# A four-layer graph network: five block pairs in two ticks, and the last 102 pair turns moved among the third layer's products

## The chip, the cores and the metric

One core of a Trainium2 chip runs the whole kernel. The metric is the device time of one execution in microseconds; lower is better.

## What is computed

6250 nodes with 128 features and 100000 edges sorted by destination go through four graph layers; behind each stands `x = layernorm(x + layer(x))`. Cut to what the change touches:

```python
# second layer (L1): xn = node @ Wn ; f = ssp(edge @ We1 + be1) @ We2 + be2
agg = segment_sum(xn[dst] * f, src, N)               # summed at the SOURCE node
x   = layernorm(x + node + ssp(agg @ W2 + b2) @ W3 + b3)
# third layer (L2): graph convolution with degree norm and self loops
h   = x @ W.T
out = segment_sum(h[src] * dinv[src] * dinv[dst], dst, N) + dinv**2 * h + b
# fourth layer (L3): sum over the neighbours, then two dense products
h   = relu((segment_sum(x[src], dst, N) + x) @ W1 + b1) @ W2 + b2
```

## The kernel before

The 6250 nodes are 49 blocks of 128. Engines run their own instruction streams in order and meet at semaphores (`wait_ge`, `then_inc`).

**Second layer.** `plain_layer("cf", ...)` runs 208 ticks (`TICKS`), four groups of 128 edges each. GpSimd gathers 4 rows of messages with four indirect DMAs into a ring ten ticks deep (L2352), VectorE makes a 0/1 matrix (L1146), TensorE multiplies (L2279), VectorE adds the four results into the sums (L1083). When a set of up to four blocks has all its edges (`due`), `finish_second` takes it through a chain over nine ticks: transpose, product with W2 (L2161), softplus on ScalarE, product with W3 (L2132), layer norm, transpose (L2127), product with the third layer's weight (L2132), and its rows in three bfloat16 parts on VectorE (L1162 to L1175). The last two sets, 11 and 12, are due at ticks 203 and 208, so ticks 208 to 217 finish them (`AFTER = 18` empty ticks are allowed for that).

**Block pairs.** The third and fourth layer are computed with a dense adjacency matrix. It is built beside the ticks of the second layer in 625 pieces (`PAIRS`), in this kernel called pairs, three to a tick from tick 5 on (`pairs_at`). One turn j has, on VectorE, three small operations that make the left side of pair j (L1119 twice, L1123); on ScalarE the copy of finished pair j-5 from PSUM (L1742) and then two Sign activations for pair j (L1752); on TensorE four 128x256 bfloat16 products of pair j-4 (L2256, L2257), for 25 pairs two small ones more (L2260). The pairs alternate between two PSUM banks. SyncE stores five pairs at a time to `adjacency` in HBM (L2511); its next instructions are the loads of the third layer.

**Third and fourth layer.** `dense_layers` runs 25 windows of two blocks for each layer (`NW = 25`). A window is 98 products of 128x384 bfloat16 on TensorE (L2226; the last window of a layer has 49), in PSUM banks 0 and 1 or 2 and 3; the adjacency columns come from HBM as two units per window into four buffers (L2523). Behind a window VectorE sums three parts (L1236), ScalarE and VectorE do the layer norm (L1759, L1252, L1764), and VectorE writes the parts for the fourth layer (L1272 to L1276). Before the first product TensorE waits that all 625 pairs are copied, and the loads wait that all are stored:

```python
e.wait_ge(pair_kept, PAIRS)                      # TensorE, dense_layers
for k in range(2):                               # SyncE, dense_moves
    e.wait_ge(pairs_out[k], 16 * len(range(k, A_CHUNKS, 2)))
e.wait_ge(plain_product, TICKS)
```

Of the kernel before, what the change touches and what calls it, by code (L numbers as in the profile page):

```python
# [6 lines left out]
ALU = mybir.AluOpType  # L7
# [3 lines left out]
P = 128  # L11
# [32 lines left out]
TICK_PAIRS = 3  # L44
# [44 lines left out]
assert -(-(PAIRS + KEEP_LAG) // TICK_PAIRS) + FIRST_PAIRS < TICKS + AFTER  # L89
# [93 lines left out]
def build_program(nc, A, out):  # L183
    with ExitStack() as ctx:
# [169 lines left out]
        edge_at, edge_src = part([P, BUCKETS]), part([P, BUCKETS])  # L354
# [5 lines left out]
        nplus = [part([P, GRP * P]) for _ in range(2)]  # L360
        message_at = taken[0]
# [14 lines left out]
        assert taken[0] <= message_at  # L376
# [16 lines left out]
        assert sign_at + PAIR_RING * (WN + 1) <= before_ring + RING * (D + 2)  # L393
# [8 lines left out]
        dense_sum = [part([P, 2, D]) for _ in range(2)]  # L402
        dense_res = [part([P, 2, D]) for _ in range(2)]
        dense_rest = part([P, 2, D])
# [6 lines left out]
        assert 2 * unit_words <= RING * (D + 2) and 2 * unit_words <= (NB + 1) * (D + 2)  # L411
# [104 lines left out]
        pair_bank = bank[3:5]  # L516
# [28 lines left out]
        def vector(e):  # L545
# [216 lines left out]
            def rest(dense):  # L762
# [349 lines left out]
                def pair_turns(tick):  # L1112
                    for j in pairs_at(tick):
# [12 lines left out]
                def plain_layer(layer, which, base, row, finish):  # L1126
                    added, hots, banks = None, plain_hots[layer], plain_banks[layer]
                    depth = len(hots)
                    for t in range(TICKS + depth + 1 + AFTER):
# [4 lines left out]
                        if layer == "cf" and dense:  # L1134
                            finish(done, added)
                            pairs = pair_turns(done)
# [17 lines left out]
                def finish_second(t, added):  # L1154
                    for n in due(t, 9):
# [4 lines left out]
                        if dense:  # L1160
                            for k, b in enumerate(blocks):
                                q = own(e.tensor_scalar(part_of(0, b, 0), bank[2][:, k * P:(k + 1) * P],  # L1162
                                                        inv_sqrt_deg[:, bass.ds(b, 1)], None, ALU.mult))
                            after(q)
                            for k, b in enumerate(blocks):
                                q = own(e.scalar_tensor_tensor(part_left[k],
                                                               bank[2][:, k * P:(k + 1) * P],
                                                               inv_sqrt_deg[:, bass.ds(b, 1)], part_of(0, b, 0),
                                                               ALU.mult, ALU.subtract))
# [6 lines left out]
                        else:  # L1176
                            for k, b in enumerate(blocks):
                                i = e.tensor_scalar(row_of(acc, b), bank[2][:, k * P:(k + 1) * P],
                                                    inv_sqrt_deg[:, bass.ds(b, 1)], None, ALU.mult)
# [3 lines left out]
                    for n in due(t, 5):  # L1183
# [4 lines left out]
                        for k, b in enumerate(blocks_of(1, n)):  # L1188
                            i = e.scalar_tensor_tensor(res[n % 4][:, k, :], row_of(x_sb, b), 2.0,
                                                       bank[2][:, k * P:(k + 1) * P], ALU.mult, ALU.add)  # L1190
# [307 lines left out]
        def scalar(e):  # L1498
# [61 lines left out]
            def rest(dense):  # L1560
# [175 lines left out]
                def pair_turn(j):  # L1736
                    n = j - KEEP_LAG
                    if n >= 0:
                        e.wait_ge(pair_done, n + 1)
                        if n // CHUNK > 1:  # L1740
                            e.wait_ge(pairs_out[n // CHUNK % 2], 16 * (n // CHUNK // 2))
                        e.copy(staged[n // CHUNK % 2][:, 2 * (n % CHUNK):2 * (n % CHUNK) + 2, :],  # L1742
                               pair_bank[n % 2][:, :].rearrange("p (k d) -> p k d", k=2)).then_inc(pair_kept, 1)
                    if j < PAIRS:
# [3 lines left out]
                        if j >= PAIR_RING:  # L1748
                            e.wait_ge(pair_done, j - PAIR_RING + 1)
                        for k in range(2):  # L1750
                            q = 2 * j + k
                            ins = e.activation(pair_sign[j % PAIR_RING][:, k, :], row_start[w % ROWS_DEEP][:, :], ACT.Sign,  # L1752
# [14 lines left out]
                def dense_layers():  # L1767
                    for w in range(NW):
                        dense_root(w)
# [25 lines left out]
                for t in range(TICKS + AFTER):  # L1795
                    for n in due(t, 8):
                        set_keep(n, third_buf, bank[0], n2_xturned, n2_third, n2_xkept)
# [94 lines left out]
        def tensor(e):  # L1892
# [60 lines left out]
            def rest(dense):  # L1953
# [183 lines left out]
                freed = {0: None, 2: None}  # L2137
# [6 lines left out]
                def finish_second(t):  # L2144
                    for n in due(t, 9):
                        e.wait_ge(n2_xkept, n + 1)
                        bank_free(2, n2_rows, n + 1)
                        set_times(n, bank[2], third_buf, gcn_w, n2_third)
                    for n in due(t, 8):
                        e.wait_ge(n2_x, 2 * n + 1)  # L2150
                        bank_free(0, n2_xkept, n + 1)
                        set_turn(n, bank[0], xb[n % 2], n2_xturned)
                    for n in due(t, 5):
                        e.wait_ge(n2_plus, n + 1)
                        bank_free(2, n2_res, n + 1)
                        set_times(n, bank[2], nplus, mats["L1_gnn_W3"], n2_second)
# [54 lines left out]
                def dense_layers():  # L2211
                    e.wait_ge(pair_kept, PAIRS)
                    for w in range(2 * NW):
                        layer, n = w // NW, w % NW
                        if w > 1:
                            e.wait_ge(dense_taken, w - 1)
                        for h in range(2):
                            u = 2 * w + h
                            e.wait_ge(unit_in[u % UNIT_BUFS], unit_value(u))
                            for at in range(UNIT_SB * h, min(UNIT_SB * (h + 1), NB)):  # L2220
# [8 lines left out]
                            ins.then_inc(units_done, 1)  # L2229
                    for step in range(3):  # L2230
# [13 lines left out]
                def pair_turns(tick):  # L2244
                    for j in pairs_at(tick):
# [6 lines left out]
                        if n > 1:  # L2252
                            e.wait_ge(pair_kept, n - 1)
                        for k in range(2):
                            to, signs = pair_bank[n % 2][:, k * WN:(k + 1) * WN], pair_sign[n % PAIR_RING]
# [8 lines left out]
                def plain_layer(layer, base, finish, fill=no_work):  # L2264
                    hots, banks = plain_hots[layer], plain_banks[layer]
                    depth = len(hots)
                    for n in range(TICKS + AFTER):
                        finish(n)
                        pairs = pair_turns(n) if layer == "cf" and dense else iter(())
# [27 lines left out]
                if dense:  # L2297
# [3 lines left out]
                    freed[2] = (bucket_steps, 11)  # L2301
# [168 lines left out]
        def sync(e):  # L2470
# [7 lines left out]
            def rest(dense):  # L2478
# [23 lines left out]
                def dense_moves():  # L2502
# [3 lines left out]
                    for c in range(A_CHUNKS):  # L2506
# [6 lines left out]
                    for k in range(2):  # L2513
                        e.wait_ge(pairs_out[k], 16 * len(range(k, A_CHUNKS, 2)))
                    e.wait_ge(plain_product, TICKS)
                    for u in range(2 * UNITS):
# [4 lines left out]
                        w, lo = u // 2 % NW, u % 2 * UNIT_SB  # L2521
                        n = min(UNIT_SB, NB - lo)
                        e.dma_start(units[u % UNIT_BUFS][:, 0:n, :].rearrange("p s d -> p (s d)"),  # L2523
                                    adjacency[w, :, lo * WN:(lo + n) * WN]).then_inc(unit_in[u % UNIT_BUFS], 16)
                    e.wait_ge(out_written, 16 * NW)
# [176 lines left out]
```

## Time and profile before

| | us |
|---|---|
| median of 3 runs (lowest, highest) | 3766.83 (3763.55, 3771.4) |
| the profiled execution's own time | 3763.53 |
| its span in the trace | 3761.7 |
| first gather of the second layer to its last product | 1812.3 to 2887 |
| from there to the first product of the third layer | 2887 to 2938.0 |
| third layer's products | 2938.0 to 3332.7 |
| fourth layer to the end | 3332.7 to 3761.7 |

The profiled execution took 3763.53 us, 1.8 us more than its span. PE is TensorE, DVE is VectorE, ACT is ScalarE, POOL is GpSimd, SP is SyncE; a q behind an engine means its sequencer.

### The profile page before, as it was taken

Reading aid. Unit: us, or ns where it says so; the run is one execution under the profiler, and the core shown is the slowest. Engines: PE = TensorE matmul, PEld = TensorE weight load, DVE = VectorE, ACT = ScalarE, POOL = GpSimd, SP = SyncE. Lnnn points to the kernel's source line nnn. Section 1 sums busy time; section 2 is a strip of 40 time slices with the busy share of each in tenths; the row PEclk is TensorE's granted clock in tenths of the full one; section 3 lists DMA queues with packets and bytes.
Section 4 is the critical chain, followed back from the end, with each engine's and each line's share of the span. In section 5 each row is a group of like instructions: output and inputs, shape, how many; then the busy total and the mean of one; then the engine's idle time right before and its main releaser. Section 6 shows DMA issues by size and latency. Waiting matters only on the chain.

```text
span 3761.7 us, 64419 instructions
## 1 busy us (share of the span) xinstructions
PE 2813.4 (75%) x18690; PEld 2125.6 (57%) x18791; DVE 2429.3 (65%) x9159; ACT 1853.3 (49%) x4465; POOL 1857.7 (49%) x1971
## 2 busy tenths in 40 slices
PE   7477777777777856666566666666665899999998
PEld 7355656566665646656445555555554455566665
DVE  5489998888888888999666667666666322221111
ACT  3066666666666741000278888888888111111111
POOL 0377777677766743333677777777774000000000
PEclk9789999999999969898788889888888899999999
DMA  2776666666656617999444444444443555555553
GB/s 59 132 174 156 158 156 147 142 153 147 148 142 153 155 35 249 329 324 321 133 132 126 133 134 136 133 136 125 133 134 111 218 197 200 206 212 197 200 197 137
DMA packets 429661, 621.44 MB, mean 165 GB/s; under 512 B 64854, under 2 KB 329358, under 8 KB 416505
## 3 DMA queue, kind: packets, MB, share of 16 engines
q1 hardware_dynamic: 282927, 403.18, 34.0%
q0 software_dynamic: 75296, 179.75, 18.7%
q10 hardware_dynamic: 71082, 34.28, 3.3%
q8 instruction: 160, 2.62, 0.3%
q14 instruction: 196, 1.61, 0.2%
HBM read 414.86 MB, written 202.10 MB: 164 GB/s over the span
## 4 chain that ended last, share of the span: by engine, by line
PE 35%; DVE 28%; issue 13%; ACT 12%; DMA 6%; POOL 3%; DVEq 2%; ACTq 1%; SPq 0%; another core or an unknown queue 0%; POOLq 0%
PE bank L2226 21%; ACT arena L1752 6%; DVE acc L943 4%; DMA message_table<-arena 4%; DVE arena L1347 3%; PE bank L2279 2%; POOL arena L2352 2%; ACT arena L1742 2%; DVE arena L588 2%; PE bank L2256 2%; PE bank L2317 2%; DVE acc L1083 2%; DVE arena L839 2%; PE bank L2257 2%; DVE arena L587 2%
## 5 line engine op out<-in xcount | busy, mean ns | idle before, releaser
L2352 POOL DMA_INDIRECT arena<-gat_table,pick x832 | 866.7, 1042 | 343.8 <-issue 244.8
L2352 POOL DMA_INDIRECT arena<-message_table,pick x832 | 815.7, 980 | 256.3 <-issue 247.9
L1752 ACT ACTIVATE arena<-arena 128x257 bf16<-128x257 f32 x1250 | 580.2, 525 | 5.2 <-DMA arena<-row_starts 5.2
L2279 PE MATMUL bank<-arena 128*128 128x128 f32 x1664 | 359.7, 316 | 128.2 <-issue 73.1
L1083 DVE TENSOR_TENSOR acc<-acc,bank 128x128 f32 x832 | 237.1, 285 | 335.1 <-PE bank L2279 301.9
L1236 DVE TENSOR_REDUCE arena<-bank 128x128 f32<-128x384 f32 x98 | 50.2, 553 | 579.9 <-PE bank L2226 579.9
L1742 ACT CAST arena<-bank 128x512 bf16<-128x512 f32 x625 | 368.1, 589 | 105.8 <-PE bank L2257 70.7
L2226 PE MATMUL bank<-arena 128*128 128x384 bf16 x2401 | 403.6, 327 | 7.8 <-DMA arena<-adjacency 7.8
L2226 PE MATMUL bank<-arena,acc 128*128 128x384 bf16 x2401 | 401.1, 325 | 0.0
L2279 PEld LDWEIGHTS bank<-arena 128*128 128x128 f32 x1664 | 289.6, 226 | 166.1 <-issue 98.3
L2121 PE MATMUL bank<-arena 128*128 x1664 | 257.5, 311 | 122.9 <-DVE arena L1347 100.4
L2226 PEld LDWEIGHTS bank<-arena 128*128 128x128 bf16 x2401 | 235.4, 98 | 163.6 <-issue 10.3
L2226 PEld LDWEIGHTS bank<-arena,acc 128*128 128x128 bf16 x2401 | 233.7, 97 | 154.8
L943 DVE SCALAR_TENSOR_TENSOR acc<-acc,arena,bank 128x129 f32 x832 | 286.6, 344 | 51.4 <-issue 22.5
L2121 PEld LDWEIGHTS bank<-arena 128*128 128x128 f32 x1664 | 229.8, 218 | 150.3 <-issue 150.0
L1759 ACT ACTIVATE rstd<-moments,eps_col 128x2 f32<-128x2 f32 (+1 forms) x50 | 14.8, 296 | 594.9 <-DVE moments L1246 594.9
L2033 PE MATMUL bank<-w_L_gnn_We,arena 128*128 128x128 f32 x1568 | 291.7, 309 | 0.0
L2256 PE MATMUL bank<-arena,pick 128*128 128x256 bf16 x624 | 178.9, 306 | 147.0 <-ACT arena L1742 102.2
L2256 PE MATMUL bank<-arena,local 128*128 128x256 bf16 x626 | 183.5, 311 | 136.4 <-ACT arena L1742 95.9
L1612 ACT ACTIVATE arena<-bank,c_L_gnn_be 128x512 f32<-128x512 f32 x196 | 135.2, 690 | 302.5 <-PE bank L2041 300.2
L2023 PEld LDWEIGHTS bank<-arena 128*128 128x128 f32 x1664 | 237.4, 212 | 78.6 <-issue 64.8
L1600 ACT ACTIVATE arena<-arena 128x128 f32<-128x128 f32 x832 | 264.0, 390 | 23.1 <-DVE arena L926 23.0
(369 smaller groups left out, 5725.2 us busy)
## 6 DMA issues: line engine op xcount, KB each, us to landing
adjacency<-arena SPq DMA_DIRECT2D x125, 640.0 KB
message_table<-arena POOLq DMA_DIRECT2D x208, 256.0 KB, 5.3
filter_table<-arena SPq DMA_DIRECT2D x196, 256.0 KB, 3.5
arena<-adjacency SPq DMA_DIRECT2D x25, 1600.0 KB
acc<-adjacency SPq DMA_DIRECT2D x25, 1600.0 KB
arena<-adjacency SPq DMA_DIRECT2D x25, 1536.0 KB
acc<-adjacency SPq DMA_DIRECT2D x25, 1536.0 KB
xt<-edge_cols SPq DMA_DIRECT2D x131, 256.0 KB
```

The lines of the kernel that those rows point to most:

```text
L943: e.scalar_tensor_tensor(a, a, small["scale"][:, g % 2, q + s:q + s + 1], sum_place(t, s), ALU.mult, ALU.add).then_inc(summed, 1)
L1083: e.tensor_tensor(a, a, banks[t % len(banks)][:, s * P:(s + 1) * P], ALU.add).then_inc(sums, 1)
L1600: ins = e.activation(hot[t % 3][:, s, :], hot[t % 3][:, s, :], ACT.Copy, scale=weight[:, s:s + 1])
L1742: e.copy(staged[n // CHUNK % 2][:, 2 * (n % CHUNK):2 * (n % CHUNK) + 2, :], pair_bank[n % 2][:, :].rearrange("p (k d) -> p k d", k=2)).the ...
L1752: ins = e.activation(pair_sign[j % PAIR_RING][:, k, :], row_start[w % ROWS_DEEP][:, :], ACT.Sign, scale=-1.0, bias=edge_at[:, q:q + 1])
L2023: ins = e.matmul(sum_place(t, s), hot[t % 3][:, s, :], gathered[:, slot(t, s), 0:D + 1], start=True, stop=True)
L2033: ins = e.matmul(bank[1][:, s * P:(s + 1) * P], magn[u % 2][:, s * P:(s + 1) * P], mats["L1_gnn_We2"][:, :], start=False, stop=True)
L2121: ins = e.matmul(spread_bank(n)[:, s * P:(s + 1) * P], hot_n[n % HN][:, s * P:(s + 1) * P], xn[:, bass.ds(b, 1), :].rearrange("p o d -> p ...
L2226: ins = e.matmul(bank[2 * (w % 2) + k][:, 0:3 * D], units[u % UNIT_BUFS][:, at - UNIT_SB * h, k * P:(k + 1) * P], node_parts[layer][:, at, ...
L2256: e.matmul(to, pair_src[n % PAIR_RING][:, 0, k, :], signs[:, k, 0:WN], start=True, stop=False)
L2279: ins = e.matmul(banks[n % depth][:, s * P:(s + 1) * P], hots[n % depth][:, s, :], gathered[:, slot(n, s, DEPTH[layer]), 0:D], start=True, ...
L2352: e.indirect_dma_start(out=dst, out_offset=None, in_=table, in_offset=bass.IndirectOffsetOnAxis(ap=index, axis=0)).then_inc(done, 16)
```

## The change

Five things, all on the path of sorted edges:

- Ticks 5 to 207 take two and three pair turns alternately (2.5 on average instead of 3), ticks 208 to 217 two each. That makes 508 turns before tick 208 (`EARLY`) and 528 in all (`DONE`); before, all turns were over after tick 214.
- The remaining 102 turns go into the first 18 windows of the third layer, five or six to a window: on TensorE one pair behind every seventh or eighth pair of products, on ScalarE and VectorE ahead of the window's own work.
- Pairs rotate through three PSUM banks (2, 3, 4) in the second layer and banks 4, 5, 6 in the third; the chain of `finish_second` has two banks (0 and 1) instead of three.
- SyncE stores a window's pieces and loads the unit of the window after next in turn. The third layer starts when pair 523 is copied, not 625; a unit waits only for the pieces of its own window.
- Buffers move (`edge_at`, `edge_src`, the dense layers' small buffers, a second set of Sign buffers).

```diff
+def pairs_by(tick):
+    return sum(2 + t % 2 for t in range(FIRST_PAIRS, min(tick, TICKS))) + 2 * max(min(tick, TICKS + 10) - TICKS, 0)
+
 def pairs_at(tick):
-    first = TICK_PAIRS * (tick - FIRST_PAIRS)
-    return range(max(first, 0), max(min(first + TICK_PAIRS, PAIRS + KEEP_LAG), 0))
+    return range(pairs_by(tick), pairs_by(tick + 1))
+
+EARLY = pairs_by(TICKS)
+DONE = pairs_by(TICKS + AFTER)
+LATE = DONE - PAIR_LAG
+LATE_KEPT = DONE - KEEP_LAG
+
+def late_by(w):
+    return DONE + -(-(PAIRS + KEEP_LAG - DONE) * min(w, LATE_WINDOWS) // LATE_WINDOWS)
+
+def late_pairs(w):
+    return range(late_by(w), late_by(w + 1))
...
-        pair_bank = bank[3:5]
+        pair_bank = bank[2:5]
+        def bank_of_pair(n):
+            return pair_bank[n % 3] if n < LATE else bank[4 + n % 3]
...
 # VectorE, dense_layers
+                        run(pair_turns(late_pairs(w)))
                         dense_part(w)
...
 # ScalarE, dense_layers
                     for w in range(NW):
+                        for j in late_pairs(w):
+                            pair_turn(j)
...
                         dense_root(w)
...
 # TensorE, finish_second: times(n2_third), times(n2_second) on bank 0, both transposes and n2_first on bank 1
-                        if n:
-                            e.wait_ge(n2_plus, n)
+                        bank_free(1, n2_plus, n + 1)
...
 # TensorE, dense_layers
-                    e.wait_ge(pair_kept, PAIRS)
+                    e.wait_ge(pair_kept, LATE_KEPT)
                     for w in range(2 * NW):
                         layer, n = w // NW, w % NW
+                        pairs = pair_turns(late_pairs(w) if layer == 0 else ())
+                        every = NB // (len(late_pairs(w)) + 1)
...
+                                if at % every == every - 1 and at < NB - 1 and at not in (UNIT_SB - 1,):
+                                    next(pairs, None)
...
 # TensorE, pair_turns
-                        if n > 1:
-                            e.wait_ge(pair_kept, n - 1)
+                        if n >= len(pair_bank):
+                            e.wait_ge(pair_kept, n - len(pair_bank) + 1)
...
 # SyncE, dense_moves (blocks_out stores five pairs, unit loads one unit)
+                    for stage in range(-2, NW):
+                        kept = (EARLY, DONE)[stage + 2] if stage < 0 else late_by(stage + 1)
+                        while stored < min((kept - KEEP_LAG) // CHUNK, A_CHUNKS):
+                            blocks_out(next(chunks))
+                            stored += 1
+                        if stage == -1:
+                            for u in range(UNIT_BUFS):
+                                unit(u)
+                        if stage >= 0:
+                            for u in (2 * stage + UNIT_BUFS, 2 * stage + UNIT_BUFS + 1):
+                                unit(u)
```

What stands on TensorE where the third layer begins, before the change: the last pairs, the last set's transpose (L2127) and product (L2132), and then whole windows.

```order
L2256 MATMUL bank<-arena,local 128x256
L2257 MATMUL bank<-arena,local 128x256
L2260 MATMUL bank<-r_L_gnn_att_src 128x128
L2127 MATMUL bank<-ident,arena 128x128 x2
L2132 MATMUL bank<-gcn_w,arena 128x128 x2
L2226 MATMUL bank<-arena 128x384 x98
L2226 MATMUL bank<-arena,acc 128x384 x98
```

And after it (L2168 is the product that was L2132, L2265 that was L2226, L2298 and L2299 those that were L2256 and L2257):

```order
L2168 MATMUL bank<-gcn_w,arena 128x128 x2
L2298 MATMUL bank<-arena,local 128x256
L2299 MATMUL bank<-arena,local 128x256
L2298 MATMUL bank<-arena,local 128x256
L2299 MATMUL bank<-arena,local 128x256
...
L2265 MATMUL bank<-arena 128x384 x14
L2298 MATMUL bank<-arena,local 128x256
L2299 MATMUL bank<-arena,local 128x256
L2298 MATMUL bank<-arena,local 128x256
L2299 MATMUL bank<-arena,local 128x256
L2265 MATMUL bank<-arena 128x384 x14
```

Two pairs still stand between the last set's product and the first window, and every 14 products of a window are followed by one pair's four.

On SyncE, at the same place, before the change the last nine stores and then loads alone:

```order
L2511 DMA adjacency<-arena 128x2560 x9
L2523 DMA arena<-adjacency 128x6400
L2523 DMA arena<-adjacency 128x6144
L2523 DMA acc<-adjacency 128x6400
L2523 DMA acc<-adjacency 128x6144
```

After it (L2554 the store, L2571 the load) the store of pairs 515 to 519 is the last ahead of the four first loads, and each later couple of loads stands behind one or two stores:

```order
L2554 DMA adjacency<-arena 128x2560 x3
L2571 DMA arena<-adjacency 128x6400
L2571 DMA arena<-adjacency 128x6144
L2571 DMA acc<-adjacency 128x6400
L2571 DMA acc<-adjacency 128x6144
L2554 DMA adjacency<-arena 128x2560
...
L2571 DMA arena<-adjacency 128x6400
L2571 DMA arena<-adjacency 128x6144
```

## Rows read from the trace of the kernel before

**Rows 1.** The page, 40 slices of the span: TensorE's busy tenths, its granted clock.

```profile
PE   7477777777777856666566666666665899999998
...
PEclk9789999999999969898788889888888899999999
```

**Rows 2.** Four stretches: engines' busy us (instructions), PEclk, DMA share, GB/s.

```profile
1812.00:2887.00 1075.00, 677.81 (x4434) 539.58 (x4434) 713.25 (x3200) 866.80 (x2038) 815.68 (x832) 0.85 0.41 128
2887.00:2938.00 51.00, 22.61 (x111) 13.01 (x110) 24.70 (x106) 31.58 (x78) 0.00 (x0) 0.64 0.27 104
2938.00:3333.00 395.00, 394.96 (x2403) 234.35 (x2404) 91.72 (x296) 51.55 (x144) 0.00 (x0) 0.99 0.57 209
3333.00:3762.00 429.00, 418.38 (x2598) 262.03 (x2595) 66.78 (x242) 56.43 (x153) 0.00 (x0) 0.99 0.52 186
```

**Rows 3.** The gathers, second layer: ns min/median/max, starts; idle before (us, times).

```profile
L2352 POOL DMA_INDIRECT arena<-message_table,pick x832: 943/947/4310, 1812.3 to 2880.4; - x167
...
  issue: 247.9, 813
  PE bank L2279: 5.5, 18
...
  PE bank L2279: 14.3, 3
```

**Rows 4.** Waits of the second layer: us in total, times, longest.

```profile
DVE acc L1083 <- PE bank L2279: 301.1, 138, 7.0
...
PE bank L2256 <- ACT arena L1742: 186.0, 201, 6.2
```

**Rows 5.** Timeline near tick 207 (start, us): two gathers, one pair's four products.

```profile
2879.18 0.95 POOL L2352 DMA_INDIRECT arena<-message_table,pick  x1 [0.30 <-issue]
...
2880.10 0.27 PE L2256 MATMUL bank<-arena,pick 128*128 128x256 bf16 x1
...
2880.43 0.95 POOL L2352 DMA_INDIRECT arena<-message_table,pick  x1 [0.30 <-issue]
...
2880.54 0.39 PE L2279 MATMUL bank<-arena 128*128 128x128 f32 x2
```

**Rows 6.** L2226 alone, 300 us of each dense layer: PE (count), PEld, PEclk, DMA, GB/s.

```profile
3000.00:3300.00 300.00, 300.00 (x1837) 178.47 (x1836) 1.00 0.56 202
3400.00:3700.00 300.00, 289.41 (x1730) 169.12 (x1728) 1.00 0.55 197
```

**Rows 7.** Timeline at the start of a third-layer window.

```profile
3068.31 9.47 PE L2226 MATMUL bank<-arena 128*128 128x384 bf16 x57
...
3068.58 1.02 DVE L1236 TENSOR_REDUCE arena<-bank 128x128 f32<-128x384 f32 x2 [9.84 <-PE bank L2226]
...
3073.01 0.48 ACT L1764 ACTIVATE arena<-arena,shift,rstd 128x128 bf16<-128x128 f32 x1
...
3074.31 0.43 DVE L1276 TENSOR_TENSOR arena<-arena 128x256 bf16<-128x256 f32 x1
```

**Rows 8.** Timeline of the second layer's end, VectorE's sum and one pair; ScalarE.

```profile
2888.65 0.28 DVE L1083 TENSOR_TENSOR acc<-acc,bank 128x128 f32 x1
...
2888.98 0.41 DVE L1119 TENSOR_SCALAR local<-r_L_gnn_att_src,arena 128x128 bf16<-128x128 bf16 x2
2889.43 0.23 DVE L1123 TENSOR_SCALAR local<-local 128x256 bf16<-128x256 bf16 x1
...
2910.21 0.57 ACT L1742 CAST arena<-bank 128x512 bf16<-128x512 f32 x1
...
2911.49 0.57 ACT L1742 CAST arena<-bank 128x512 bf16<-128x512 f32 x1
...
2921.74 0.30 ACT L1704 ACTIVATE rstd<-moments,eps_col 128x2 f32<-128x2 f32 x1 [5.04 <-DVE moments L1103]
...
2928.61 0.38 ACT L1734 COPY arena<-bank 128x256 f32<-128x256 f32 x1
```

**Rows 9.** Timeline of the hand-over to the third layer.

```profile
2928.74 0.32 SPq L2511 DMA_DIRECT2D adjacency<-arena  x1
...
2931.68 0.79 SPq L2523 DMA_DIRECT2D arena<-adjacency  x2
...
2933.59 0.28 DVE L1175 TENSOR_TENSOR arena<-w_L_gnn_We,arena 128x128 f32 x1
...
2938.04 1.44 PE L2226 MATMUL bank<-arena 128*128 128x384 bf16 x4 [7.78 <-DMA arena<-adjacency]
```

More of the change, by code:

```diff
@@ L43 @@
 FIRST_PAIRS = 5
-TICK_PAIRS = 3
+LATE_WINDOWS = 18
 PAIR_LAG = 4
@@ L360, in build_program @@
         nplus = [part([P, GRP * P]) for _ in range(2)]
+        edge_at, edge_src = part([P, BUCKETS]), part([P, BUCKETS])
         message_at = taken[0]
@@ L401, in build_program @@
         node_parts.append(part([P, NB, 3 * D], BF16))
-        dense_sum = [part([P, 2, D]) for _ in range(2)]
-        dense_res = [part([P, 2, D]) for _ in range(2)]
-        dense_rest = part([P, 2, D])
+        dense_sum, dense_res = ([t[:, k * 2 * D:(k + 1) * 2 * D].rearrange("p (k d) -> p k d", k=2) for k in range(2)] for t in xt)
+        dense_rest = local[1][:, 0:2 * D].rearrange("p (k d) -> p k d", k=2)
         dense_turned = [part([P, 2 * D]) for _ in range(2)]
@@ L1110, in set_shift, with pair_turns @@
                                            ).then_inc(shifted, 1)
-                def pair_turns(tick):
-                    for j in pairs_at(tick):
+                def pair_turns(pairs):
+                    for j in pairs:
                         if j < PAIRS:
@@ L1161, in finish_second @@
                             for k, b in enumerate(blocks):
-                                q = own(e.tensor_scalar(part_of(0, b, 0), bank[2][:, k * P:(k + 1) * P],
+                                q = own(e.tensor_scalar(part_of(0, b, 0), bank[0][:, k * P:(k + 1) * P],
                                                         inv_sqrt_deg[:, bass.ds(b, 1)], None, ALU.mult))
@@ L1189, in finish_second @@
                             i = e.scalar_tensor_tensor(res[n % 4][:, k, :], row_of(x_sb, b), 2.0,
-                                                       bank[2][:, k * P:(k + 1) * P], ALU.mult, ALU.add)
+                                                       bank[0][:, k * P:(k + 1) * P], ALU.mult, ALU.add)
                         i.then_inc(n2_res, 1)
@@ L1768, in dense_layers @@
                     for w in range(NW):
+                        for j in late_pairs(w):
+                            pair_turn(j)
+                        if w == LATE_WINDOWS:
+                            for k in range(2):
+                                e.wait_ge(pairs_out[k], 16 * len(range(k, A_CHUNKS, 2)))
                         dense_root(w)
@@ L2242, in busy_work, with pair_turns @@
                         e.matmul(bank[0][:, :], ones_b[:, :], hot_n[0][:, 0:2 * P].bitcast(BF16), start=True, stop=True)
-                def pair_turns(tick):
-                    for j in pairs_at(tick):
+                def pair_turns(pairs):
+                    for j in pairs:
                         n = j - PAIR_LAG
@@ L2268, in plain_layer @@
                         finish(n)
-                        pairs = pair_turns(n) if layer == "cf" and dense else iter(())
+                        pairs = pair_turns(pairs_at(n)) if layer == "cf" and dense else iter(())
                         if n >= TICKS:
@@ L2505, in dense_moves, with blocks_out @@
                     per_window = A_CHUNKS // NW
-                    for c in range(A_CHUNKS):
+                    def blocks_out(c):
                         w, at = c // per_window, c % per_window * CHUNK * 2 * WN
@@ L2512, in dense_moves, with unit @@
                                     staged[c % 2][:, :, :].rearrange("p s d -> p (s d)")).then_inc(pairs_out[c % 2], 16)
[L2513 to L2516, printed above, removed]
+                    def unit(u):
+                        w, lo = u // 2 % NW, u % 2 * UNIT_SB
+                        n = min(UNIT_SB, NB - lo)
+                        if u == 0:
+                            e.wait_ge(plain_product, TICKS)
+                        if u == 1:
+                            e.wait_ge(pair_done, EARLY)
                         if u == 2:
@@ L2520, in dense_moves @@
                             e.wait_ge(units_done, u - UNIT_BUFS + 1)
-                        w, lo = u // 2 % NW, u % 2 * UNIT_SB
-                        n = min(UNIT_SB, NB - lo)
+                        if u < UNITS and u % 2 == 0:
+                            for k in range(2):
+                                e.wait_ge(pairs_out[k], 16 * len(range(k, per_window * (w + 1), 2)))
                         e.dma_start(units[u % UNIT_BUFS][:, 0:n, :].rearrange("p s d -> p (s d)"),
                                     adjacency[w, :, lo * WN:(lo + n) * WN]).then_inc(unit_in[u % UNIT_BUFS], 16)
+                    chunks = iter(range(A_CHUNKS))
+                    stored = 0
+                    for stage in range(-2, NW):
[9 more added lines that the diff above has]
+                                unit(u)
+                    for u in range(UNITS + UNIT_BUFS, 2 * UNITS):
+                        unit(u)
                     e.wait_ge(out_written, 16 * NW)
```

49 lines of the change are left out of this document (29 added, 20 removed).

## The prediction

> **What bounds the kernel now.** I read the slices first, then a table of four stretches, then each stretch for the engine that never waits in it. The slices show TensorE at five to seven tenths until about 2900 us and at nine from there on, with full clock [rows 1]. The table names two regimes and a gap between them [rows 2]. In the second layer (1812 to 2887) no engine is full: ScalarE 866.8 us of 1075, GpSimd 815.7, TensorE 677.8. From 2938 to 3333 TensorE is busy 394.96 us of 395.
>
> In the second layer the biggest busy time misleads. The gathers are the pace: 832 in a row from 1812.3 to 2880.4, 947 ns median, and of the idle time between them 247.9 us in 813 places is "issue" (0.30 us each), only 5.5 us a wait for TensorE [rows 3]. A gather starts every 1.25 us [rows 5], so 832 need 1040 us; they took 1069 (1812.3 to 2881.4), the other 28 us being gathers longer than the median (mean 815.7/832 = 980 ns, 33 ns more). VectorE waits 301 us for TensorE's products, TensorE's pairs 186 us for ScalarE's copies [rows 4], but these are engines that sit in one tick's loop behind the gathers, with a ring of ten ticks (51 us) ahead of them; the last product is out 6 us behind the last gather [rows 2, 3]. The pair turns therefore lie beside the gathers. They are on the path only at the end of the layer.
>
> In the third layer TensorE has nothing left: 1837 products in 300 us are 163.3 ns each at a granted clock of 1.00, the 2.4 GHz level [rows 6]; 384 columns at that level are 160.0. A window of 98 is 16.0 us.
>
> **The change part by part.**
>
> *Fewer turns in ticks 5 to 207.* Per tick ScalarE loses half a turn, 0.64 us at 1.28 us a turn (copy to copy, 2910.21 to 2911.49, [rows 8]). The gathers wait for 5.5 us in all, so this is worth nothing but what it does to the gathers' own length. Bounds: 0, and the 28 us above, if every gather fell to the median. I take 2 us, near the lower end: only a sixth of the pair work goes (508 turns before tick 208 instead of 609), and nothing in the rows says that it is what makes gathers long; the whole surplus times a sixth to a fifth would be 5 at most. The third PSUM bank lets TensorE run one turn further ahead of ScalarE; it cuts into the 186 us of waits [rows 4], which are covered by the same gathers. The last product may come 0.5 us earlier.
>
> The Trainium skill (GPSIMD Engine Reference, section 8, Key points) says that GpSimd shares its SBUF interfaces with VectorE, so that two-input or two-port VectorE instructions hold it up; fewer bfloat16 operations of the pairs would then shorten the gathers. By that rule the gain is some share of the long gathers' surplus; no row here tells how much of it belongs to the pairs.
>
> *The end of the second layer.* The last sum is out at 2888.9, the first product of the third layer starts at 2938.04: 49 us [rows 8, 9]. Two things run in it. Set 12 goes through its nine ticks, with root (L1704) at 2921.74, the last copy (L1734) at 2928.61 and its last row at 2933.9; and 21 turns end at 2928.7, then store, 2.9 us, then load, 6.4 us [rows 8, 9]. The second ends last. Now: ticks 208 to 211 carry two turns instead of three, and ScalarE's copies pace TensorE there, so root comes 4 x 1.28 = 5.1 us earlier, at 2916.6. But ticks 213 to 215, nearly empty of Signs before, now carry six turns (7.7 us) between root and last copy: 2916.6 + 0.5 (root) + 7.7 + 1.8 (four normalising activations) = 2926.6 instead of 2928.6. The rows then end at about 2932, pair 522 is copied at about 2931.5. The first load waits for pair 519, copied behind L1734 at about 2927.3; with issue and 6.4 us, and behind a store that takes 2.9 us alone, of which I count 1 to 2, it lands at 2935 to 2936.5. So the third layer starts at about 2935.5, 2.5 us earlier. Bounds: the rows alone (2932 and another 2 for a quicker chain: 8 us earlier), and 3 us later, if the chain's two banks instead of three (set 11's transpose must leave bank 1 before set 12's first product) and the wait of turn 508 for the last product cost a turn or two each.
>
> *The late pairs.* Pairs 524 to 624 are 101, each four products of 256 columns. Rows 5 have one such group between two others: 2880.10 to 2880.54, 0.44 us, or 110 ns a product; the same comes from the window's products, 256 columns 106.7 ns plus the 3.3 that a 384 one has over its columns. 101 x 0.44 = 44.4 us; four of these pairs are on the diagonal and add eight small products, 0.4 us. There is no gap on TensorE to put them in [rows 6]. That inserted work is paid in full the fourth layer shows: its windows already carry five other products with three waits among the 98, and there 1730 products fit into 300 us, 173.4 ns each, so 98 take 17.0 us, 1.0 more [rows 6]. Sum: **+44.8 us**, windows of 18.2 to 18.7 us.
>
> *Does a window wait for the turns?* ScalarE starts them when it has normalised the window before, 5.2 us after the boundary (3068.31 to 3073.5), VectorE 6.4 us after (3074.7) [rows 7]. TensorE's third place in a window comes after 21 pairs of products and two pairs, 6.9 + 0.9 = 7.8 us; it needs a bank that ScalarE's first turn frees at 5.8. The fifth, at about 13, needs VectorE's first turn (0.68 us, [rows 8]), ready at 7.1. Turns are five or six: 7.7 us of ScalarE beside the 51.55/25 = 2.1 us that it is busy in a window now. Margins 2 and 6 us: cost nothing; if that cover were gone, 1 to 2 us a window.
>
> *SyncE's queue.* The load of a window's first unit now stands behind one or two stores of the running window, the last at about 14 us into it. What is queued behind is needed 4 + 18 us later; two loads and a store, 3.8 MB, take 18 us at the stretch's 209 GB/s [rows 2], which is what the windows ask for today and not a limit. Nothing.
>
> **The sum.** The profiled execution took 3763.5. Gathers -2, last product -0.5, start -2.5, late pairs +44.8: **+39.8**, 3803.3. The median of the runs shown is 3766.8, 3.3 above the profiled one, which is as fast as the fastest (3763.55). Against the median the same sum is 3806.6. I give 3805, between.
>
> **The rivals.** A measurement of this kernel tells about 0.2% (7.5 us) from no change.
>
> *A, the forecast,* 0.73: 3805, own range 3797 to 3814.
>
> *B, the windows wait,* 0.09: ScalarE's or VectorE's turns come later than the place on TensorE that needs them, 1 to 2 us in each of 18 windows, 18 to 36 more: 3823 to 3841. For it: a margin of 2 us on one place; a long wait in one window also delays the window's own work. Against: the margins above, and one window's slack for the chain.
>
> *C, the gathers get much faster,* 0.10: with fewer pair instructions most of the 28 us of long gathers goes: 3780 to 3795. Against: VectorE's turns fall by a sixth, not to nothing. Even all of it, 28, with the start 8 us earlier leaves +9.
>
> *D, not slower: TensorE hides the late pairs,* 0.04: its weight loads are busy only 178.5 of 300 us [rows 6], and if the 300 us of products overlapped more than they seem, 404 short ones could slide into them. Then only the gains are left: 3805 - 45 = 3760 to 3762, within 0.2%. It decides if a pair costs less than 0.1 us in a window. Against: 384 columns need 160.0 of the 163.3 ns, so all windows together have 98 x 3.3 ns = 0.3 us of room each, and the fourth layer pays.
>
> [...]
>
> *E, faster,* 0.04: the ticks are not paced by the gathers but by ScalarE and TensorE, which the waits of rows 4 would suggest. Half a turn less in 203 ticks would be 130 us, cut by the gathers' own floor to 28; with 8 at the start and a part of D's that makes 3755 or less. It needs two things that the rows speak against.
>
> **Numbers.** Slower is A, B, C: 0.92; within 0.2%: 0.04; faster: 0.04. The range leaves out the upper half of B, the lower part of C, D and E: 3786 to 3822.
>
> **What the profile would show.** Gathers 1812 to 2879, with 1.25 us between starts: right about the pace; over 10 us less in all: C. First product of the third layer at 2933 to 2938. L2265 and the pairs between them without idle time, TensorE busy 100%, windows of 18.2 to 18.7 us for 18 windows and 16.0 behind them; the third layer 440 us instead of 395, the fourth as before. A wait of TensorE for ScalarE or VectorE inside the windows is B. A window of 16.0 to 16.3 with its pairs inside is D. The prediction would be wrong at its root if the second layer's ticks became shorter than four gathers at their old pace.

## The result, and the profile after

| | before | changed |
|---|---|---|
| median of 6 runs (lowest, highest), us | 3768.11 (3763.55, 3771.4) | 3807.16 (3805.14, 3816.8) |
| ratio of the runs, 95% interval | | 1.0108 [1.0095, 1.0121] |
| the profiled execution, its span | 3763.53, 3761.7 | 3812.99, 3811.2 |

The changed kernel is 1.1% slower, 36 to 46 us by the interval; 39.8 were forecast. The profiled execution lies 5.8 us above its median, so only stretches inside the traces are compared, and a second trace of the same kernel (e8 below, 3820.3 us span) is read beside it.

First the four stretches again, cut where the last product and the first window stand now (columns as in [rows 2]):

```profile
1812.00:2893.00 1081.00, 673.20 (x4014) 550.70 (x4014) 654.94 (x2897) 746.28 (x1737) 820.30 (x832) 0.79 0.38 115
2893.00:2942.00 49.00, 23.92 (x115) 14.69 (x113) 24.32 (x115) 34.75 (x87) 0.00 (x0) 0.64 0.27 97
2942.00:3386.00 444.00, 443.58 (x2836) 275.98 (x2837) 152.39 (x595) 182.70 (x441) 0.00 (x0) 0.99 0.60 221
3386.00:3811.00 425.00, 414.87 (x2577) 259.94 (x2575) 65.13 (x237) 55.06 (x149) 0.00 (x0) 0.99 0.52 185
```

In the second layer ScalarE has given up 120 us of its 866.8 and VectorE 58 of 713.25, and the stretch is no shorter. The third layer is 49 us longer in this cut, 433 more instructions on TensorE, all of it busy.

The gathers (columns as in [rows 3]), and what waits in the second layer (columns as in [rows 4]):

```profile
L2394 POOL DMA_INDIRECT arena<-message_table,pick x832: 943/947/4676, 1811.7 to 2884.7; - x167
...
  issue: 247.6, 812
  PE bank L2321: 5.8, 19
```

```profile
DVE acc L1111 <- PE bank L2321: 335.7, 113, 6.7
...
PE bank L2321 <- issue: 246.2, 110, 5.2
ACT arena L1771 <- PE bank L2299: 196.1, 104, 5.4
...
PE bank L2298 <- ACT arena L1771: 41.5, 28, 4.5
```

GpSimd keeps its row of [rows 3] to 0.3 us in both waits. TensorE's wait for ScalarE's copies has fallen from 186 us [rows 4] to 41.5, with the third bank and the fewer turns (which of the two did it is not told apart); in its place stand ScalarE's wait for TensorE and TensorE's own idle time ahead of L2321. Nothing of it reaches the end of the layer.

The hand-over (timeline, then three pieces of the chain that ended last), and the first product of the fourth layer (TensorE's timeline):

```profile
2895.32 0.28 DVE L1111 TENSOR_TENSOR acc<-acc,bank 128x128 f32 x1
...
2942.42 0.80 PE L2265 MATMUL bank<-arena 128*128 128x384 bf16 x2 [6.18 <-DMA arena<-adjacency]
```

```profile
2933.48 0.26 ACT arena L1763
...
2934.24 0.32 SPq L2554
2934.68 7.61 DMA arena<-adjacency
```

```profile
3382.41 0.81 PE L2265 MATMUL bank<-arena,acc 128*128 128x384 bf16 x4
```

From the last sum to the first window 46.8 us (2895.6 to 2942.42) instead of 49.1 [rows 8, 9]. It still waits for a load, the one behind pair 519's store (L2554 at 2934.24). The third layer takes 3382.41 - 2942.42 = 439.99 us; before it took 3332.70 - 2938.04 = 394.66. That is +45.3.

One boundary of windows, as in [rows 7], with its late pairs:

```profile
2980.23 2.45 PE L2265 MATMUL bank<-arena,acc 128*128 128x384 bf16 x14
2982.52 2.78 PE L2265 MATMUL bank<-arena 128*128 128x384 bf16 x16
...
2985.13 0.27 PE L2298 MATMUL bank<-arena,local 128*128 128x256 bf16 x1
...
2985.57 2.77 PE L2265 MATMUL bank<-arena 128*128 128x384 bf16 x16
...
2987.54 0.56 ACT L1771 CAST arena<-bank 128x512 bf16<-128x512 f32 x1
2987.67 0.43 DVE L1301 TENSOR_TENSOR local<-x_sb,arena 128x256 f32<-128x256 f32 x1 [1.72 <-ACT arena L1795]
```

A late pair holds TensorE from 2985.13 to 2985.57, the forecast 0.44 us. ScalarE's first copy stands 5.0 us behind the boundary, and no instruction of TensorE waits. Windows with five and six pairs are 18.2 and 18.65 us apart, those from the nineteenth on 16.0.

What the forecast did not have is the last tick:

```profile
2884.74 0.95 POOL L2394 DMA_INDIRECT arena<-message_table,pick  x1 [0.30 <-issue]
...
2889.06 0.77 PE L2321 MATMUL bank<-arena 128*128 128x128 f32 x2 [4.70 <-issue]
...
2893.04 0.63 PE L2321 MATMUL bank<-arena 128*128 128x128 f32 x2
```

TensorE now keeps up with the gathers, stands idle for 4.70 us until the last four are there, and does the last tick's products at 0.21 us for the 256 columns of a pair's product, the 1.2 GHz level. The last product ends 8.9 us behind the start of the last gather, before 6.6.

### The profile page after: what moved, and what is told of

Same layout as the page of the kernel before. It is cut to its first block, busy times and chain, and to the rows that moved or that the text cites. A ratio compares the mean times of both kernels' runs of the same rounds, so it can differ in the third digit from the quotient of the medians.

```text
span 3811.2 us, 64446 instructions
## 1 busy us (share of the span) xinstructions
PE 2852.3 (75%) x18690; PEld 2172.4 (57%) x18791; DVE 2428.8 (64%) x9159; ACT 1865.8 (49%) x4465; POOL 1862.9 (49%) x1971
## 4 chain that ended last, share of the span: by engine, by line
PE 41%; DVE 29%; issue 14%; DMA 7%; ACT 5%; DVEq 2%; POOL 1%; ACTq 1%; SPq 0%; POOLq 0%
PE bank L2265 20%; PE bank L2321 5%; DMA message_table<-arena 5%; DVE acc L971 4%; PE bank L2298 3%; PE bank L2299 3%; DVE acc L1111 3%; DVE arena L1376 2%; DVE arena L616 2%; DVE arena L867 2%; PE bank L2359 2%; DVE arena L1174 2%; DVE arena L615 2%; PE bank L2077 2%; DVE arena L1366 1%
## 5 line engine op out<-in xcount | busy, mean ns | idle before, releaser
L2321 PE MATMUL bank<-arena 128*128 128x128 f32 x1664 | 392.0, 343 | 341.3 <-issue 246.2
L1783 ACT ACTIVATE arena<-arena 128x257 bf16<-128x257 f32 x1250 | 572.0, 512 | 5.6 <-DMA arena<-row_starts 5.6
L2321 PEld LDWEIGHTS bank<-arena 128*128 128x128 f32 x1664 | 316.6, 247 | 397.0 <-issue 286.2
L1111 DVE TENSOR_TENSOR acc<-acc,bank 128x128 f32 x832 | 236.9, 285 | 408.6 <-PE bank L2321 342.5
L2265 PE MATMUL bank<-arena 128*128 128x384 bf16 x2401 | 412.0, 327 | 6.2 <-DMA arena<-adjacency 6.2
L2265 PE MATMUL bank<-arena,acc 128*128 128x384 bf16 x2401 | 409.1, 325 | 0.0
L1264 DVE TENSOR_REDUCE xt<-bank 128x128 f32<-128x384 f32 x98 | 50.2, 553 | 535.7 <-PE bank L2265 535.7
L2265 PEld LDWEIGHTS bank<-arena 128*128 128x128 bf16 x2401 | 235.1, 98 | 156.7 <-issue 8.6
L2265 PEld LDWEIGHTS bank<-arena,acc 128*128 128x128 bf16 x2401 | 233.6, 97 | 149.4
L2157 PEld LDWEIGHTS bank<-arena 128*128 128x128 f32 x1664 | 224.5, 213 | 155.1 <-issue 154.7
L2059 PEld LDWEIGHTS bank<-arena 128*128 128x128 f32 x1664 | 237.4, 212 | 80.2 <-issue 65.0
L1629 ACT ACTIVATE arena<-arena 128x128 f32<-128x128 f32 x832 | 264.1, 390 | 22.2 <-DVE arena L954 22.1
L2069 PEld LDWEIGHTS bank<-w_L_gnn_We,arena 128*128 128x128 f32 x1568 | 245.9, 198 | 33.9 <-issue 4.5
L2059 PE MATMUL bank<-arena 128*128 128x129 f32 x1664 | 253.2, 300 | 12.1 <-issue 7.2
L1376 DVE TENSOR_SCALAR_CACHE_REDUCE arena<-arena,iota_part 128x128 f32<-128x128 uint8 x832 | 236.9, 343 | 1.0 <-DMA arena<-local_rows 1.0
```

Of the source, the lines that this page charges most:

```text
L1111: e.tensor_tensor(a, a, banks[t % len(banks)][:, s * P:(s + 1) * P], ALU.add).then_inc(sums, 1)
L1376: i = e.tensor_scalar(hot_n[n % HN][:, s * P:(s + 1) * P], local_in[n // LT % 2][:, at:at + P], iota_part[:, 0:1], 0.0, ALU.is_equal, ALU.add,
L1629: ins = e.activation(hot[t % 3][:, s, :], hot[t % 3][:, s, :], ACT.Copy, scale=weight[:, s:s + 1])
L1783: ins = e.activation(sign_of(j)[:, k, :], row_start[w % ROWS_DEEP][:, :], ACT.Sign, scale=-1.0, bias=edge_at[:, q:q + 1])
L2059: ins = e.matmul(sum_place(t, s), hot[t % 3][:, s, :], gathered[:, slot(t, s), 0:D + 1], start=True, stop=True)
L2069: ins = e.matmul(bank[1][:, s * P:(s + 1) * P], magn[u % 2][:, s * P:(s + 1) * P], mats["L1_gnn_We2"][:, :], start=False, stop=True)
```

## The experiments

Seven edits ran, and the changed kernel once more. Times are in us. The ratios are to the kernel before, run beside each; "turns a tick" and "late" count pair turns beside the gathers and in the third layer (one more than the late pairs); "sum to start" is from the end of the last L1111 (or L1083) to the first product of the third layer. In the edits of e2, e3, e4 and e6 the new `return` stands in `pairs_by`, in place of the line that e1 removes.

| kernel | turns a tick | late | last minus first gather start | sum to start | third layer | ratio [95%] |
|---|---|---|---|---|---|---|
| before | 3 | 0 | 1068.1 | 49.1 | 394.7 | 1 |
| changed | 2.5 | 102 | 1073.0 | 46.8 | 440.0 | 1.0108 [1.0095, 1.0121] |
| e8, changed again | 2.5 | 102 | 1071.7 | 46.9 | 439.9 | 1.0106 [1.009, 1.0121] |
| e1 | 3 | 0 | 1073.1 | 47.7 | 393.9 | 0.9999 [0.999, 1.0007] |
| e2 | 3 | 17 | 1070.7 | 31.0 | 401.0 | 0.9971 [0.9961, 0.998] |
| e3 | 3.15 | 0 | 1070.6 | 26.6 | 395.3 | 0.9932 [0.9919, 0.9945] |
| e4 | 2 | 204 | 1067.2 | 48.1 | 501.8 | 1.0279 [1.0264, 1.0294] |
| e5, half of a late pair's products | 2.5 | 102 | 1072.4 | 46.9 | 416.5 | 1.0058 [1.0043, 1.0074] |
| e6 | 4 | 0 | 1137.6 | 26.6 | 395.0 | 1.0117 [1.0102, 1.0132] |
| e7, from before | 3.15 | 0 | 1063.3 | 26.4 | 394.8 | 0.9919 [0.9905, 0.9933] |

**e1, all but the move.** Three turns to a tick in the changed frame:

```diff
-    return sum(2 + t % 2 for t in range(FIRST_PAIRS, min(tick, TICKS))) + 2 * max(min(tick, TICKS + 10) - TICKS, 0)
+    return min(3 * max(tick - FIRST_PAIRS, 0), PAIRS + KEEP_LAG)
```

> The changed kernel with three turns in every tick as before the change, all over after tick 214 and none in the third layer; what is left of the change is the three banks for pairs, the two banks for the chain of the sets, and the loads that no longer wait for the last store. Theory (late pairs are the whole loss, 0.44 us each on a full TensorE): the third layer is back at 394.7 us, its start comes 1 to 3 us earlier because the first load does not wait 2.9 us for the last store; 3765 to 3768 where the kernel before takes 3768. Rival (the chain with two banks costs something at the end of the layer, and the late pairs less than 0.44 us): start 3 to 6 us later, 3771 to 3775. Rival (ticks follow ScalarE's turns): no difference to before from this edit, 3768.

Ratio 0.9999, within 0.1% of no change: banks, buffers and the order of loads are worth nothing that can be told. The trace has the small gain in its place, 1.4 us from last sum to start. The rival with a dearer chain is out. What follows: the whole loss hangs on where the turns stand.

**e2, only the tail's turns late.**

```diff
-LATE_WINDOWS = 18
+LATE_WINDOWS = 4
...
+    return 3 * max(min(tick, TICKS) - FIRST_PAIRS, 0) + 2 * max(min(tick, TICKS + 2) - TICKS, 0)
...
-            return pair_bank[n % 3] if n < LATE else bank[4 + n % 3]
+            return pair_bank[n % 3] if n < LATE else bank[4 + (n - LATE + 1) % 3]
```

> Three turns in ticks 5 to 207, two each in ticks 208 and 209, and only the last 17 turns in the first four windows of the third layer. Theory (turns beside the gathers are free, turns behind the last gather are on the path, late pairs cost 0.44 us): 16 pairs add 7 us to the third layer, and the last set's chain without turns in its way ends some 15 us earlier, start near 31 to 35 us behind the last sum instead of 49; together 7 to 9 us faster than before, 3759 to 3762. Rival (the chain of the last sets is its own bound and the turns in it are hidden): start no earlier, 3773 to 3776.

Ratio 0.9971, 7 to 15 us faster; the theory's 7 to 9 are at the lower edge of that, and the rival, which had it slower, is out. Both terms are there: the start 31.0 us behind the last sum instead of 49.1, and the third layer 6.4 us longer for 16 pairs.

**e3, everything beside the gathers.**

```diff
+    return min((63 * max(tick - FIRST_PAIRS, 0) + 19) // 20, PAIRS + KEEP_LAG)
...
-EARLY = pairs_by(TICKS)
+EARLY = min(pairs_by(TICKS), PAIRS)
```

> 3.15 turns to a tick, so that all 630 are over by tick 205: none behind the last gather, none in the third layer. Theory (gathers pace the ticks): ticks as long as before, gathers of 980 ns mean, chain of the last set alone behind the last sum; start 14 to 17 us earlier, third layer 394.7 us; 3751 to 3755. Rival (ticks follow ScalarE's and TensorE's turns): 5% more turns to a tick, 0.19 us a tick or 39 us, less 15 at the end; 3785 to 3795.

Ratio 0.9932, 25 us faster where 13 to 17 were expected. The ticks did not lengthen (1070.6 us of gathers beside 1068.1 and 1073.0); the rival's 39 us are not there. The tail was undersized: 26.6 us instead of 49.1 are 22.5. The 21 turns of ticks 208 to 214 are 26.9 us of ScalarE's time at 1.28 us each, so 22.5 of these 26.9 were on the path of the last set.

**e4, more of the change.**

```diff
-LATE_WINDOWS = 18
+LATE_WINDOWS = 20
...
+    return 2 * max(min(tick, TICKS) - FIRST_PAIRS, 0) + 2 * max(min(tick, TICKS + 10) - TICKS, 0)
```

> Two turns to a tick instead of 2.5, 204 turns late instead of 102, in the first 20 windows. Theory: the second layer stays as long as in the changed kernel (gathers at their pace), the third layer takes another 102 x 0.44 = 45 us; 3850 to 3853 if no window waits. Rival B (windows wait for ScalarE's turns): at ten turns a window TensorE reaches its third place after 4.8 us, before ScalarE's first copy at 5.8, so 1 us or more a window, 3860 to 3880. Rival (ticks follow the turns): half a turn less is 0.64 us a tick, 130 us faster in the second layer; 3720. Rival (TensorE hides late pairs): 3807.

3865.38 us median beside 3761.33 of before. The second layer is as long with two turns as with three, and the third 107 us longer for 203 pairs. At the changed kernel's 0.45 us a pair that would be 91; of the other 16 us, 14.3 are rival B, in its place (timeline, and waits between 2953 and 3380):

```profile
2979.39 0.56 ACT L1771 CAST arena<-bank 128x512 bf16<-128x512 f32 x1
...
2980.10 0.27 PE L2298 MATMUL bank<-arena,local 128*128 128x256 bf16 x1 [0.76 <-ACT arena L1771]
```

```profile
PE bank L2298 <- ACT arena L1771: 14.3, 19, 0.8
```

With ten turns a window TensorE reaches its third place before ScalarE's first copy and waits 0.8 us in 19 windows. At five or six it does not wait.

**e5, the price of a late pair.** Two of the four products of each pair from `LATE` on are left out, so those pieces of the adjacency matrix are not the right ones; all else stays:

```diff
-                            e.matmul(to, pair_src[n % PAIR_RING][:, 0, k, :], signs[:, k, 0:WN], start=True, stop=False)
-                            ins = e.matmul(to, pair_src[n % PAIR_RING][:, 1, k, :], signs[:, k, 1:WN + 1],
-                                           start=False, stop=(pair != w))
+                            half = n >= LATE
+                            ins = e.matmul(to, pair_src[n % PAIR_RING][:, 0, k, :], signs[:, k, 0:WN], start=True,
+                                           stop=(half and pair != w))
+                            if not half:
+                                ins = e.matmul(to, pair_src[n % PAIR_RING][:, 1, k, :], signs[:, k, 1:WN + 1],
+                                               start=False, stop=(pair != w))
```

> The changed kernel, but of each late pair's four products on TensorE the two second ones are left out (the adjacency pieces of pairs 524 to 624 are then not the differences that they should be); all waits, turns of ScalarE and VectorE, stores and loads stay. Theory (the columns on a full TensorE are the price, 110 ns a product): 202 products less, 22.2 us, third layer 417.8 us instead of 440.0. Rival (the price of a late pair is its three waits and the change of operands, not its columns): third layer 430 us or more.

```profile
2941.48 0.80 PE L2265 MATMUL bank<-arena 128*128 128x384 bf16 x2 [6.20 <-DMA arena<-adjacency]
```

```profile
3357.95 1.30 PE L2265 MATMUL bank<-arena,acc 128*128 128x384 bf16 x7
```

416.5 us, 23.5 less: 202 products at 110 ns are 22.2. The other 1.3 lie in the first window (18.65 us instead of 21.45 with 12 products fewer), which starts at the lower clock level: products of 384 columns stood 0.32 us apart for 2.8 us here and for 5.9 in the changed kernel. How long that lasts differs as much between kernels with no late pairs (3.1 us in e1, 5.7 in e3), so it is no price of the pairs. The columns are the price; the waits cost nothing that shows.

**e6, where the cover ends.**

```diff
+    return min(4 * max(tick - FIRST_PAIRS, 0), PAIRS + KEEP_LAG)
```

with `EARLY` as in e3.

> Four turns to a tick in ticks 5 to 162, none later, none late. Where does the cover of the gathers end? A turn is 1.28 us of ScalarE, so four are 5.12 us of a tick of 5.13, and the sets' own work on ScalarE comes on top, some 8 us each. Theory (gathers pace as long as ScalarE's work in a tick is under 5.13 us, and the ring of ten ticks lends 51 us): ScalarE falls behind by some 75 us over these ticks, the gathers wait for about 30 of them, TensorE catches up later; 3750 to 3775. Rival (3.15 turns were already at the edge and each further turn costs its 1.28 us): 0.85 x 1.28 x 158 = 170 us slower than with 3.15, 3905.

3809.27 us, 43 slower than before and some 70 slower than 3.15 turns. The theory's range, 15 to 40 us above e3's and e7's time, was too low by a factor of about two at its upper end, and the rival's 170 us were too many by more than two. GpSimd does wait now (idle before its gathers):

```profile
  issue: 241.7, 793
  PE bank L2321: 85.3, 38
```

ScalarE was busy 728.78 us of 808 while these ticks ran (1812 to 2620), 90%, not 100%: besides its work it and TensorE wait for each other (TensorE 223.3 us for the copies). I had counted ScalarE's work and left that loop out. That it is the loop that sets this pace is read from the waits; no run varied it alone.

**e7, the same edit in the kernel before.**

```diff
-    first = TICK_PAIRS * (tick - FIRST_PAIRS)
-    return range(max(first, 0), max(min(first + TICK_PAIRS, PAIRS + KEEP_LAG), 0))
+    by = [min((63 * max(t - FIRST_PAIRS, 0) + 19) // 20, PAIRS + KEEP_LAG) for t in (tick, tick + 1)]
+    return range(by[0], by[1])
```

> The kernel before with one edit, 3.15 turns to a tick instead of 3, so that they are over by tick 205; two banks for pairs, three for the chain, the old order of SyncE, nothing late. Theory (the end of the layer was the whole reserve and the rest of the change brings nothing): as with all turns in the ticks in the changed frame, start of the third layer 26 to 28 us behind the last sum, ratio to before 0.992 to 0.995. Rival (three banks for pairs are needed for the higher rate): ticks longer, ratio 0.997 or more.

3734.7 us median beside 3766.14 of before, ratio 0.9919: 25 to 36 us faster, with e3 (whose interval overlaps) the best here, and without anything of the change. Two banks carry 3.15 turns as well as three banks do. What ends last is now the chain of the last set alone:

```profile
2910.09 0.28 DVE L1175 TENSOR_TENSOR arena<-w_L_gnn_We,arena 128x128 f32 x1
...
2910.43 0.82 PE L2226 MATMUL bank<-arena 128*128 128x384 bf16 x2 [3.32 <-DVE arena L1175]
```

**e8, the changed kernel again.** No edit.

> The changed kernel once more, for a second trace. If the later last product (8.5 us behind the last gather instead of 6.2) belongs to the change, it is there again; if it is how this execution fell, the distance is 6 to 8 us. Gathers' mean within 979 to 987 ns in either case, if nothing of the pairs makes them long. Third layer 440 us.

Third layer 439.9 us, sum to start 46.9, gathers' mean within the band. The last tick is there again, the last product 9.0 us behind the last gather's start (timeline of TensorE):

```profile
2898.14 0.77 PE L2321 MATMUL bank<-arena 128*128 128x128 f32 x2 [4.70 <-issue]
...
2902.12 0.62 PE L2321 MATMUL bank<-arena 128*128 128x128 f32 x2
```

In e5, which is the same kernel up to there, it is 6.8 us with 2.90 us of idle time ahead (only its last two pairs at the lower level), and in e4 with still fewer turns 4.6. So fewer turns alone do not bring it; whether the last tick meets the lower clock level varies, and the two traces of the changed kernel are too few to call it a part of the change.

## Why the prediction was right

- **The bound of the second layer** (gathers; turns beside them free). Shown by e3 and e4: 2, 2.5, 3 and 3.15 turns a tick leave 1063 to 1073 us of gathers, in no order of the turns. Rival E, ticks paced by ScalarE and TensorE, would have moved e4 by 130 us. It begins to be right only near four turns (e6).
- **Gathers 2 us shorter.** Not seen: in the two traces of the changed kernel they took 1073.0 and 1071.7 us, in that of before 1068.1. Across all kernels with up to 3.15 turns the means are 975 to 987 ns, the lowest with 3.15 turns (e7), where most of VectorE's pair work lies beside them. The term is zero, and rival C with it.

The trace of before shows what stands beside the long gathers, and it is not the pairs but the tick's 0/1 matrix, L1146, a comparison of two fp32 inputs (timeline; the third line is a gather of usual length with pair work beside it):

```profile
2343.60 0.69 DVE L1146 TENSOR_TENSOR arena<-iota_free,local 128x512 f32<-128x512 f32 x1
2343.64 1.47 POOL L2352 DMA_INDIRECT arena<-message_table,pick  x1 [0.31 <-issue]
...
2345.41 0.94 POOL L2352 DMA_INDIRECT arena<-message_table,pick  x1 [0.30 <-issue]
2345.55 0.41 DVE L1119 TENSOR_SCALAR local<-r_L_gnn_att_src,arena 128x128 bf16<-128x128 bf16 x2
```

The first of these gathers starts inside L1146 and ends 0.82 us behind it (2343.60 + 0.69 + 0.82 = 2345.11). In this trace 110 gathers start inside L1146; of the 82 of them that took over 1.0 us, all but one end 0.81 to 0.83 us behind it, and all 51 gathers of 1.1 to 1.5 us are among them. The 110 hold 26.4 of the 28 us above the median (3.4 of that is one gather of 4.3 us at the layer's start), while the 324 gathers with pair instructions and no L1146 beside them have a mean of 949 ns. In the other traces, too, over 95% of the time above 947 ns, 23 us in e7 and 33 in e1, lies in gathers that overlap this instruction; how they fall beside it, and not the number of turns, is what the 1063 to 1073 us follow. No run left the 0/1 matrix out, so this is read from the traces alone. The Trainium skill's rule on the interfaces that GpSimd and VectorE share (GPSIMD Engine Reference, section 8, Key points), weighed in the prediction, names VectorE instructions with two SBUF inputs; the trace agrees for L1146 (0.69 us each, 208 of them), and shows nothing of it for the pairs' instructions.

- **Last product 0.5 us earlier.** Wrong in sign in both traces, 2.4 us later against the last gather; whether the change brings it is open as said.
- **Start of the third layer 2.5 us earlier.** Against the last sum 2.3 and 2.2 us. The walk through the ticks was right in its steps too: ScalarE's root for set 12 came 28.1 us behind the last sum instead of 32.8 (4.7 earlier, 5.1 forecast), the last copy, L1763, 37.7 behind it as forecast, and what waits last is the load behind pair 519's store.
- **Late pairs +44.8 us.** +45.3 and +45.2 measured, and e5 shows that it is columns. Some 0.7 us of it is the first window's longer stretch at the lower clock level, 5.9 us instead of 4.4. No window waited, as the margins said; rival B appears at double the load. Rival D failed on what it was weighed against: TensorE already had 160.0 of every 163.3 ns filled with columns. The Trainium skill (Perfetto Trace Analysis, Optimization Strategy) says that interleaving a kernel's regimes may improve performance; moving turns to this second regime did not.
- **The sum.** By the terms as measured in the traces, 45.3 - 2.3 + 2.4 = +45.4 us without the gathers; the medians give +39, at most 46. The trace of before is one of its fastest executions, 4.6 us below the median, and that of the changed kernel lies 5.8 above its own; which stretch holds these differences, no run shows. That the forecast of +39.8 meets the medians to 1 us is therefore luck in part: the gains in the gathers and at the last product, 2.5 us together, did not come, and the terms that the traces show add up to some 6 us more than the medians.

What the prediction did not ask is what the turns behind the last gather cost before the change. It gave the move of the tail's turns a few us either way; e2, e3 and e7 show 18 to 23 us on the path. The change lowered the rate beside the gathers, where turns are free, and left 20 of them in the ten ticks where they are not.

## What to carry to other kernels

Before work is moved from one stage to another, look at what each stage's pace is and put the work beside the pace setter that has room, here 832 gathers at 1.25 us each (up to 3.15 turns a tick; four were too many). A stage whose engine is full to 98% of its columns takes moved work at its full price, however well it is woven in. Then look at the last few steps of a pipelined stage: what is free in the middle is on the path once the pace setter has stopped.

## What the runs showed of the hardware

- The clock's lower level came behind 4.70 us of idle time in both traces of the changed kernel (0.21 us for 256 columns instead of 0.11). In its first trace it came behind 2.44 us too, and not behind 3.50 (timeline of TensorE):

```profile
2837.04 0.77 PE L2321 MATMUL bank<-arena 128*128 128x128 f32 x2 [2.44 <-issue]
2837.60 0.42 PE L2298 MATMUL bank<-arena,local 128*128 128x256 bf16 x1
...
2867.96 0.46 PE L2321 MATMUL bank<-arena 128*128 128x128 f32 x2 [3.50 <-DVE arena L1174]
2868.26 0.27 PE L2298 MATMUL bank<-arena,pick 128*128 128x256 bf16 x1
```

- Less work on TensorE, a slower TensorE: between 1830 and 2870 us the granted clock was 0.75 with two turns a tick, 0.79 and 0.80 with 2.5, 0.82 to 0.85 with three, 0.84 and 0.87 with 3.15, and 0.89 with four (e6, to 2620 us).
- The first window of the third layer, started after 3.3 to 7.8 us of idle time, took 17.4 to 18.8 us in kernels with no late pairs, against 16.0 for the others; its first products were at the lower level for 3.1 to 5.7 us.
- A gather takes 944 to 947 ns (median) in every kernel, and starts are 1.25 us apart where nothing holds GpSimd up. One that starts beside VectorE's L1146 (L1174 in the changed kernel) ends 0.81 to 0.83 us behind that instruction wherever that makes it longer than 1.0 us, up to 1.5 us in all (81 of 82 such gathers in the trace of before, as told above).
